# Softmax in chunks of 512, transposes issued one tile later, and 4 instead of 48 chunks of weight statistics ahead of the first head

### What is the reference?

```python
x = x + attn(layernorm(x), Wq, Wk, Wv, Wproj, ...)   # 16 query heads, 4 key/value heads, 128 wide
x = x + ffn(layernorm(x), W_up, W_gate, W_down)      # 2048 -> 8192 -> 2048

# in attn, for each head (q, k normalised and rotated)
scores = jnp.einsum('bkgtd,bksd->bkgts', qg, k) * scale
scores = jnp.where(causal, scores, -jnp.inf)
attn = jax.nn.softmax(scores, axis=-1)
y = jnp.einsum('bkgts,bksd->bkgtd', attn, v)

# in ffn, for each of the three weight matrices
scale = jnp.mean(jnp.abs(w)) + EPS
w = jnp.clip(jnp.round(w / scale), -1.0, 1.0) * scale
```

### Which lines change?

Four things are changed in the attention phase. (1) 4 chunks of pass 1 instead of 48 go ahead of the first `build_row`; three per tile follow as before, so that they now reach into the last head. (2) The maximum and the exponential of a tile are taken in chunks of up to 512 columns, joined by a `tensor_reduce` of the minima (the maxima are negated) and a `reduce_sum`. (3) The scores of a chunk wait only for the exponential of the same chunk of the tile before, and no longer for all of ScalarE's work. (4) The transposes and copies of a tile are issued after the exponential of the next tile, within a group of four tiles; the last tile of a group is transposed at once.

```diff
@@ -428,12 +428,11 @@
                     ctx.finalize(block)
                 return nc
 
-            p1_red = [0]
             p1_next = 0
             if not p1_on:
                 def emit_pass1(i):
                     pass
-            while p1_next < 48:
+            while p1_next < 4:
                 emit_pass1(p1_next); p1_next += 1
 
             def build_row(wmat, col0, bmat, bcol0, stage1, is_q, hq, dst_bf,
@@ -570,6 +569,7 @@
 
             y_dma_done = [0]
             wcol_guard = [0]
+            exp_ch_s = [0, 0, 0, 0]
             for h in range(HKV):
                 k_done = build_row(w_k, h * 128, bk_s, h * 128, ka_b, False,
                                    None, k_bf)
@@ -595,22 +595,65 @@
                     ctx.wait("vector", "gy")
                     ctx.wait("vector", "gy2")
                     pt_parity = [0]
+                    pend_pt = [None]
+                    pt_last_t = [0]
+
+                    def emit_pt(piq, pbf_done):
+                        ctx.wait("tensor", "v", pbf_done)
+                        col = piq % 4
+                        for jj in range((piq + 1 + 3) // 4):
+                            cnt4 = min(4, piq + 1 - jj * 4)
+                            par = pt_parity[0] % 2
+                            pt_parity[0] += 1
+                            if pt_parity[0] > 2:
+                                ctx.wait("tensor", "v", ctx.cnt["v"])
+                            for u in range(cnt4):
+                                jt = jj * 4 + u
+                                ctx.emit("tensor",
+                                         lambda e, jt=jt, par=par, u=u:
+                                         e.transpose(
+                                             pt_ps[:, par * 1024 + u * 128:
+                                                   par * 1024 + (u + 1) * 128],
+                                             b1[:, jt * 128:(jt + 1) * 128],
+                                             id_bf[:]), inc="t")
+                            ctx.wait("vector", "t", ctx.cnt["t"])
+                            ctx.emit("vector",
+                                     lambda e, jj=jj, cnt4=cnt4, par=par,
+                                     col=col: e.tensor_copy(
+                                         pt_bf[:].rearrange(
+                                             "p (j c) -> p j c", j=16)
+                                         [:, jj * 4:jj * 4 + cnt4,
+                                          col * 128:(col + 1) * 128],
+                                         pt_ps[:, par * 1024:
+                                               par * 1024 + cnt4 * 128]
+                                         .rearrange("p (j c) -> p j c",
+                                                    j=cnt4)), inc="v")
+                        pt_last_t[0] = ctx.cnt["t"]
+
                     for G in range(4):
                         for iq in range(4 * G, 4 * G + 4):
                             W = (iq + 1) * 128
                             nch = (W + 511) // 512
                             ctx.wait("tensor", "v", q_done)
-                            if not (G == 0 and iq == 4 * G):
-                                ctx.wait("tensor", "s", ctx.cnt["s"])
                             for c in range(nch):
                                 n = min(512, W - c * 512)
                                 last = (c == nch - 1)
+                                ctx.wait("tensor", "s", exp_ch_s[c])
                                 ctx.emit("tensor",
                                          lambda e, c=c, n=n, last=last, iq=iq:
                                          e.matmul(a_ps[:, c * 512:c * 512 + n],
                                                   q_bf[:, iq * 128:(iq + 1) * 128],
                                                   k_bf[:, c * 512:c * 512 + n],
-                                                  start=True, stop=not last))
+                                                  start=True, stop=not last),
+                                         inc=(None if last else "t"))
+                                if not last:
+                                    ctx.wait("vector", "t", ctx.cnt["t"])
+                                    ctx.emit("vector", lambda e, c=c, n=n:
+                                             e.reduce_max(
+                                                 st[:, 80 + c:81 + c],
+                                                 a_ps[:, c * 512:c * 512 + n],
+                                                 axis=AX.X, negate=True),
+                                             inc="v")
                             kd = iq % 4
                             cd = iq // 4
                             nd_ = W - cd * 512
@@ -622,55 +665,61 @@
                                          start=False, stop=True), inc="t")
                             s_done = ctx.cnt["t"]
                             ctx.wait("vector", "t", s_done)
-                            ctx.emit("vector", lambda e, W=W: e.reduce_max(
-                                st[:, 80:81], a_ps[:, 0:W], axis=AX.X,
-                                negate=True), inc="v")
+                            ctx.emit("vector", lambda e, cd=cd, nd_=nd_:
+                                     e.reduce_max(
+                                         st[:, 80 + cd:81 + cd],
+                                         a_ps[:, cd * 512:cd * 512 + nd_],
+                                         axis=AX.X, negate=True), inc="v")
+                            ctx.wait("vector", "v")
+                            if nch > 1:
+                                ctx.emit("vector", lambda e, nch=nch:
+                                         e.tensor_reduce(
+                                             st[:, 86:87], st[:, 80:80 + nch],
+                                             axis=AX.X, op=ALU.min), inc="v")
+                                ctx.wait("vector", "v")
+                                bias_col = st[:, 86:87]
+                            else:
+                                bias_col = st[:, 80:81]
                             ctx.wait("scalar", "v", ctx.cnt["v"])
-                            ctx.emit("scalar", lambda e, W=W: e.activation(
-                                w2[:, 0:W], a_ps[:, 0:W], AF.Exp,
-                                bias=st[:, 80:81], scale=1.0,
-                                accum_out=st[:, 88:89]), inc="s")
+                            for c in range(nch):
+                                n = min(512, W - c * 512)
+                                ctx.emit("scalar", lambda e, c=c, n=n,
+                                         bias_col=bias_col: e.activation(
+                                             w2[:, c * 512:c * 512 + n],
+                                             a_ps[:, c * 512:c * 512 + n],
+                                             AF.Exp, bias=bias_col, scale=1.0,
+                                             accum_out=st[:, 88 + c:89 + c]),
+                                         inc="s")
+                                exp_ch_s[c] = ctx.cnt["s"]
                             exp_done = ctx.cnt["s"]
-                            stop_at = 48 + (hq * 16 + iq + 1) * 3
+                            if pend_pt[0] is not None:
+                                emit_pt(*pend_pt[0])
+                                pend_pt[0] = None
+                            stop_at = 4 + (hq * 16 + iq + 1) * 3
                             while p1_next < stop_at and p1_next < n_p1:
                                 emit_pass1(p1_next); p1_next += 1
                             ctx.wait("vector", "s", exp_done)
-                            ctx.emit("vector", lambda e: e.reciprocal(
-                                st[:, 96:97], st[:, 88:89]), inc="v")
+                            if nch > 1:
+                                ctx.emit("vector", lambda e, nch=nch:
+                                         e.reduce_sum(
+                                             st[:, 94:95], st[:, 88:88 + nch],
+                                             axis=AX.X), inc="v")
+                                ctx.wait("vector", "v")
+                                den_col = st[:, 94:95]
+                            else:
+                                den_col = st[:, 88:89]
+                            ctx.emit("vector", lambda e, den_col=den_col:
+                                     e.reciprocal(st[:, 96:97], den_col),
+                                     inc="v")
                             ctx.wait("vector", "v")
+                            ctx.wait("vector", "t", pt_last_t[0])
                             ctx.emit("vector", lambda e, W=W: e.tensor_scalar(
                                 b1[:, 0:W], w2[:, 0:W], st[:, 96:97], None,
                                 ALU.mult), inc="v")
-                            pbf_done = ctx.cnt["v"]
-                            ctx.wait("tensor", "v", pbf_done)
```

(32 more changed lines are left out.)

### What does the profiler show before the change?

One profiled execution on the slowest core, in us unless ns is written; L12 is line 12 of the kernel. 1 busy time (PEld: TensorE's weight loads), 2 busy tenths in 40 slices (PEclk: granted clock), 3 DMA queues, 4 the chain that ended last, 5 costly groups with the idle time before them and its releaser, 6 DMA issues.

```text
span 9583.2 us, 69602 instructions; the slowest of 8 cores (9556.5 to 9583.2 us)
## 1 busy us (share of the span) xinstructions
PE 4959.5 (52%) x22987; PEld 2157.8 (23%) x22987; DVE 3227.5 (34%) x4421; ACT 1797.3 (19%) x3526; POOL 622.2 (6%) x1078
## 2 busy tenths in 40 slices
PE   1333333333333343333661115999999996764775
PEld 0111111111111111111221112444444443221222
DVE  4033332333233323332226665555555552000000
ACT  3222222222222222220111111222111221000000
POOL 0111110111011101100000000000000000000000
PEclk9755555555655565555775557999999998987998
DMA  3212221222122212213224443222122222224222
GB/s 86 64 59 62 64 62 56 62 65 64 52 63 62 65 47 64 66 47 62 77 70 125 130 132 104 81 78 77 73 79 78 78 78 100 69 75 130 67 68 75
DMA packets 326270, 722.00 MB, mean 75 GB/s; under 512 B 80576, under 2 KB 195296, under 8 KB 293792
## 3 DMA queue, kind: packets, MB, share of 16 engines
q1 hardware_dynamic: 222080, 396.44, 12.9%
q0 software_dynamic: 103840, 321.10, 11.4%
HBM read 607.32 MB, written 109.05 MB: 75 GB/s over the span
## 4 chain that ended last, share of the span: by engine, by line
PE 43%; DMA 23%; DVE 12%; ACT 10%; issue 9%; SPq 1%; another core or an unknown queue 1%; DVEq 0%; POOL 0%; ACTq 0%; POOLq 0%
PE up_ps L1173 10%; PE gt_ps L1187 9%; DMA td<-tdT_scr 6%; DMA tdT_scr<-tds 4%; PE a_ps L461 4%; DMA pw<-W_down 3%; DMA pw<-W_up 3%; DMA pw<-W_gate 3%; PE po_a L1267 3%; PE y_ps L683 3%; PE pr_ps L810 3%; PE po_b L1267 2%; ACT pdump L394 2%; DVE stt L625 2%; ACT slabA L1103 2%
## 5 line engine op out<-in xcount | busy, mean ns | idle before, releaser
L656 PE MATMUL pt_ps<-id_bf,b 128*128 128x128 bf16 x2176 | 332.8, 297 | 1359.8 <-DVE b L641 1097.7
L1173 PE MATMUL up_ps<-slabB,slabA 128*128 128x512 bf16 x4096 | 978.6, 400 | 59.9 <-ACT slabA L1103 59.9
L1187 PE MATMUL gt_ps<-slabB,slabA 128*128 128x512 bf16 x4096 | 904.9, 379 | 0.0
L394 ACT ACTIVATE pdump<-pw 128x512 f32<-128x512 f32 x768 | 478.4, 624 | 1001.0 <-DMA pw<-W_down 348.4
L610 PE MATMUL a_ps<-k_bf,q_bf 128*128 128x512 bf16 (+3 forms) x640 | 260.9, 526 | 714.7 <-ACT pdump L394 465.0
L625 DVE TENSOR_REDUCE stt<-a_ps 128x1 f32<-128x128 f32 (+15 forms) x256 | 330.1, 1290 | 689.4 <-PE a_ps L618 689.4
L1173 PEld LDWEIGHTS up_ps<-slabB,slabA 128*128 128x128 bf16 x4096 | 413.8, 102 | 593.8 <-issue 168.7
L656 PEld LDWEIGHTS pt_ps<-id_bf,b 128*128 128x128 bf16 x2176 | 185.8, 123 | 1591.7 <-issue 1591.7
L629 ACT ACTIVATE w<-a_ps,stt 128x128 f32<-128x128 f32 (+15 forms) x256 | 298.9, 1168 | 1257.6 <-DVE stt L625 1257.6
L461 PE MATMUL a_ps<-slabA,wcol_bf 128*128 128x512 bf16 x1536 | 389.1, 418 | 268.7 <-DVE wcol_bf L447 122.7
L1187 PEld LDWEIGHTS gt_ps<-slabB,slabA 128*128 128x128 bf16 x4096 | 400.8, 98 | 483.3
(11 more groups left out here) (161 smaller groups left out, 6079.3 us busy)
## 6 DMA issues: line engine op xcount, KB each, us to landing
pw<-W_down POOLq DMA_DIRECT2D x256, 256.0 KB, 3.4
pw<-W_up POOLq DMA_DIRECT2D x256, 256.0 KB, 3.4
pw<-W_gate POOLq DMA_DIRECT2D x256, 256.0 KB, 3.4
wd<-W_down SPq DMA_DIRECT2D x64, 1024.0 KB, 7.0
wu<-W_up SPq DMA_DIRECT2D x64, 1024.0 KB, 4.9
wg<-W_gate SPq DMA_DIRECT2D x64, 1024.0 KB, 7.1
td<-tdT_scr SPq DMA_DIRECT2D x512, 128.0 KB, 2.2
xt<-xb SPq DMA_DIRECT2D x32, 1024.0 KB, 6.4
```

The source lines that it names most:

```text
L394: e.activation(dmp[:], buf[:], AF.Abs, accum_out=pacc[:, i:i + 1]), inc="s")
L656: e.transpose(pt_ps[:, par * 1024 + u * 128: par * 1024 + (u + 1) * 128], b1[:, jt * 128:(jt + 1) * 128], id_bf[:]), inc="t")
L1173: tc=tc, par=par: e.matmul(up_ps[:, sub * 512:(sub + 1) * 512], ttuA[par][:, dt * 128:(dt + 1) * 128], slabB[:, dt, tc * 512:(tc + 1) * 51 ...
L1187: par=par: e.matmul(gt_ps[:, tc * 512:(tc + 1) * 512], ttgA[par][:, dt * 128:(dt + 1) * 128], slabB[:, dt, tc * 512:(tc + 1) * 512], start ...
```

### How fast was the old version?

| what | value |
|---|---|
| time, median of 2 runs | 9634.85 us (9584.12 to 9685.59) |
| the profiled execution | 9584.79 us, span 9583.2 us |
| TensorE matmul busy | 4959.5 us (52% of the span) |
| VectorE busy | 3227.5 us (34%) |
| ScalarE busy | 1797.3 us (19%) |
| GpSimd busy | 622.2 us (6%) |
| granted TensorE clock, 1500 to 2000 us (attention) | 0.57 |
| in the same 500 us: PE, DVE, ACT busy | 178.17, 151.67, 129.48 us |

### What happened to the run time?

Change in run time: -5.8%.

The changed kernel takes 9149.91 us in the median of 11 runs (fastest 9068.28); the kernel before, 9740.84 us of 10 (fastest 9584.12). In some executions the cores of a die show a lower clock and take longer; these medians contain such executions, and every comparison from here on leaves them out. So compared, the ratio is 0.9423, interval 0.9361 to 0.9486: 5.8% faster. The profiled execution took 9069.99 us, span 9067.5 us, against a span of 9583.2: 515.7 us less. The granted TensorE clock from 1500 to 2500 us, where the heads run, was 0.57 before and 0.58 after, so the clock is not what made the difference.

What follows compares the result with a forecast made beforehand. A serial chain, each engine waiting for the one before, was taken as the bound; 330 us from interleaving plus 110 at the front less 28 made 412 off 9584, 9172 us, taken as 9200; range 9060 to 9370 us.

Steps and rivals of the forecast that it cites:

- The front: Before the first head, TensorE idle while pass 1 runs: 44 chunks fewer there give back 110 us.
- The moved chunks: Pass-1 chunks return in the last head, which had none: 15 tiles at 1.9 us a tile pay about 28 us.
- Interleaving takes scores and exponential off the chain in three tiles of four: Scores under VectorE's division, exponential under the previous tile's transposes: 2.7 us for 144 tiles, 390 us, 330 after the floor.
- The narrowest group gains nothing: Narrowest group of tiles: no gain; the next about 1.3 us a tile less than reckoned, 60 us in all.
- a floor of 7.5 us a tile: ScalarE works in order; three pass-1 chunks per tile at 2.5 us each hold any tile to 7.5 us.
- Chunked instructions cost 1.1 us a tile: In the groups of wider tiles, chunked maximum and its two joining reductions take about 1.1 us off a 3.8 us saving.
- The other side: Pass 1 paces every tile, overlap yields nothing, chunk instructions add about 1 us to 256 tiles: about 9760 us; no own chance.

### Why was the prediction right in its total and wrong in its attribution?

The prediction was 9200 us with a range of 9060 to 9370, faster with a chance of 0.87; the median is 9149.91 us, the profiled run 9069.99, which is 130 us below the forecast and 10 above the lower end of the range. The main cause of the outcome is that the scores of a tile no longer wait for the weight statistics (pass 1): with that one wait freed in the kernel before, and nothing else, a head with pass 1 fell from 187.7 to 169.9 us and the time to 9296.39 us, beside 9548.20 us for the kernel before in the same set of runs. The late transposes took off nearly as much again, but only on top of it. The parts add up, in us over all 16 heads:

```
before                                              2969.7
wait freed alone                        -266.9      2702.8
+ late transposes, pass 1 moved         -211.6      2491.2
+ chunks (the full change)               +59.0      2550.2
```

From core to core of one profile these sums differ by up to 24 us, so each step stands clear of that. Outside the heads, pass 1 moved away from the front took off 108.9 us.

- **The front: 44 chunks at 2.5 us, 110 us.** Right: the first q was ready 108.9 us earlier. The rate was read from a window in which TensorE and VectorE did nothing and ScalarE only pass 1, so it could be trusted.
- **The moved chunks, 28 us in the last head.** Right in size, by luck in part. In the changed kernel the last head took 160.2 us, and 133.7 with pass 1 kept out of it: 26.5 us. But the 28 us were priced by the wait of scores for pass 1, which the change removes; what they cost now is the pace of their loads. Altogether the last head grew by only 5.3 us (154.9 to 160.2), since it also got the rest of the change.
- **Interleaving takes scores and exponential off the chain in three tiles of four, 330 us net.** This is the step that failed, twice over. The saving was credited to the order of the transposes, with the wait as a side matter. With the old wait put back and the transposes still late, a head took 191.3 us, where it took 187.7 before the change, and the time was 9561.76 us: the late transposes gave nothing. Transposes and pass 1 had run side by side, so to take one of them away only lengthened the wait for the other. And with the transposes at once but the wait freed, a head still took 174.4 us: nearly half of the gain (13.3 of 28.4 us) needs no reordering. With the wait freed, late transposes are worth 9.9 us in the widest group of four tiles (58.6 to 48.7) and 5.0 in the next, nothing in the two narrow ones: 3.3, 1.7 and 0 us a tile in three of four, where the sum had 2.7 throughout (1.4 in the second narrowest).
- **"The narrowest group gains nothing", a floor of 7.5 us a tile.** Half wrong. The floor of the pace is real: without pass 1 the narrowest group fell from 31.9 to 19.0 us, and three chunks took 7.0 us in the trace. But the group gained 2.7 us a head, and the next one 6.5 where the sum had 4.2 (three tiles at 2.7 less 1.3), because both had stood above the floor of 30 us a group (34.6 and 44.0): scores and maximum came after pass 1 instead of beside it. That gain was in the rows, as the 465.0 us that scores waited for pass 1, and the prediction used that figure only to price the moved chunks. The surplus of the two narrow groups is (2.7 + 2.3) x 16, 80 us, most of the gap between the 9172 us of the sum and the 9069.99 measured.
- **Chunked instructions cost 1.1 us a tile.** Mis-sized: with chunks undone a head fell by 3.8 us, 0.24 us over 16 tiles, and about 0.5 us a tile in the widest group (2.1 us in four). Why it is so little is not shown by a run of its own; in the traces the maxima in pieces start while scores are still written, and part of the exponential's pieces run beside another tile's transposes.
- **The other side: pass 1 stays the pace of every tile and the overlap yields nothing, 9760 us.** It fell, but its first half is what happened in the two narrow groups and, in part, in the next (41.3 us, 38.5 without pass 1). Pass 1 at three chunks in 7.0 us was simply below the 10 to 11 us that those tiles had taken. With four buffers for it the kernel took 8735.22 us, over 300 less than the change.

The total held, with luck, because the step had about the right size in the wide tiles (9.4 and 9.6 us a group, where the sum had 8.1) though it was given one cause where it has two; the freed wait in the narrow tiles, which was left out, is the larger part of what the time fell below 9172 us.

### What carries over to other kernels?

A wait on an engine's whole count also waits for unrelated work that was queued there for filling; wait for the one instruction that frees the buffer. Do that before reordering: while such a wait stands, shortening the work beside it turns into more waiting. An exponential whose maximum was complete at 2716.42 us started only at 2719.47 here, behind a chunk of pass 1 that waited for its load. Where background work with few buffers shares an engine's queue like this with a critical instruction, compare its round trip per buffer with the length of the loop, as it becomes the pace of the loop once that is shorter.

### What did the runs show of the hardware that was not expected?

One maximum over 1280 columns took 1.49 us; in pieces of 512, 512 and 256 columns it took 1.28 + 0.41 us and 0.16 us to join. The exponential of those columns took 1.42 us from its start to the end of the read of its accumulator (2894.16 to 2895.58), in three pieces, each with a read of 0.19 to 0.20 us, 1.88 us (2719.47 to 2721.35). The pieces of the maximum win some of it back, as they start under the scores, but over 16 heads the chunks cost 59 us and bought nothing.

With two buffers pass 1 needed 2.3 to 2.5 us a chunk, of which ScalarE worked 0.8. Two more buffers made each load a little slower (3.9 to 4.2 us in place of 3.4) and still took 333 us off the fastest time (9068.28 to 8735.22).
